# Taking x2's normalisation, transposes and logits one conv chunk later in a fused decoder layer

## What was changed

Only the order of the list of the first stage changes. On VectorE, norm1 (x2's normalisation) goes behind xbc1. On TensorE, the transposes of x2 go behind conv chunk 2, the logits behind chunk 3, the key projection behind the first half of z, and the ranks behind the transposes of x. On ScalarE, the copy of the transposed x2 and row_high go behind the work on chunk 2.

```diff
--- before.py
+++ after.py
@@ -292,12 +292,12 @@
         SCHEDULE = (
             ("load_x", -1), ("load_ctx", 0), ("load_w1", 1), ("dt", 0),
             ("conv0", 0), ("gate_T1", 1), ("silu0", 0), ("xbc0", 0), ("gate_T_out", 1),
-            ("conv1", 0), ("norm1", 2), ("mixed", 1), ("silu1", 0), ("xbc1", 0), ("res1", 1),
-            ("x2_T", 2), ("x2_T_out", 2), ("w2_high", 2), ("w2_low", 2), ("conv2", 0), ("silu2", 0), ("row_high", 2), ("xbc2", 0),
-            ("logits", 2), ("conv3", 0), ("split_x", -1), ("top", 2), ("silu3", 0), ("k", 1), ("norm0", 1),
-            ("k_out", 1), ("xbc3", 0), ("z0", 0), ("z_tanh0", 0), ("chosen", 2), ("z_gate0", 0),
+            ("conv1", 0), ("mixed", 1), ("silu1", 0), ("xbc1", 0), ("norm1", 2), ("res1", 1),
+            ("w2_high", 2), ("w2_low", 2), ("conv2", 0), ("silu2", 0), ("xbc2", 0), ("x2_T", 2), ("x2_T_out", 2),
+            ("row_high", 2), ("conv3", 0), ("split_x", -1), ("logits", 2), ("top", 2), ("silu3", 0), ("norm0", 1),
+            ("z0", 0), ("k", 1), ("k_out", 1), ("xbc3", 0), ("z_tanh0", 0), ("chosen", 2), ("z_gate0", 0),
             ("v", 1), ("z1", 0), ("z_tanh1", 0), ("z_gate1", 0), ("seg0", 0), ("decay0", 0), ("seg1", 0),
-            ("decay1", 0), ("ranks", 2), ("top_exp", 2), ("v_out", 1), ("turn_x", 0), ("xdt", 0), ("slots", 2),
+            ("decay1", 0), ("top_exp", 2), ("v_out", 1), ("turn_x", 0), ("xdt", 0), ("ranks", 2), ("slots", 2),
             ("weight", 2), ("x1_T", 1), ("x1_T_out", 1), ("cb", 0), ("cb_masked", 0),
             ("q", 1), ("q_out", 1), ("seg2", 0), ("seg3", 0), ("mix0", 0), ("y0", 0), ("mix1", 0), ("y1", 0),
             ("w1_high", 1), ("positions", 2), ("decay2", 0), ("mix2", 0), ("scores", 1), ("decay3", 0),
```

## The computation

```python
def _layernorm(x, axis=-1, eps=1e-05):
    m = jnp.mean(x, axis=axis, keepdims=True)
    v = jnp.var(x, axis=axis, keepdims=True)
    return (x - m) / jnp.sqrt(v + eps)
...
    # mixer
    zxbcdt = jnp.einsum('bld,ed->ble', x, in_proj_w)
    z = zxbcdt[..., :D_INNER]
    xBC = zxbcdt[..., D_INNER:D_INNER + CONV_DIM]
    dt = zxbcdt[..., D_INNER + CONV_DIM:]
    xBC_c = lax.conv_general_dilated(xBC.transpose(0, 2, 1), conv_w, ...)
    xBC = jax.nn.silu((xBC_c + conv_b[None, :, None]).transpose(0, 2, 1))
    ...
    _, y_seq = lax.scan(step, state0, inputs)
    y = y + x_part * D_full
    y = y * jax.nn.silu(z)
    y = y * jax.lax.rsqrt(jnp.mean(y * y, axis=-1, keepdims=True) + EPS) * norm_w
    return jnp.einsum('ble,de->bld', y, out_proj_w)
...
    # cross-attention
    scores = jnp.einsum('bqh,bkh->bqk', Q, K)
    attn = jax.nn.softmax(scores, axis=-1) * norm_fact
    return jnp.einsum('bqk,bkh->bqh', attn, V)
...
    # experts
    logits = -dist2 + jnp.einsum('bld,ed->ble', x, rw) + rb
    topv, topi = jax.lax.top_k(logits, TOP_K)
    w = jax.nn.softmax(topv, axis=-1)
    hidden = jax.nn.gelu(jnp.einsum('bld,efd->blef', x, w1) + b1, approximate=False)
    exp_out = jnp.einsum('blef,edf->bled', hidden, w2) + b2
...
    x = _layernorm(x + mixer(x))
    x = _layernorm(x + attention(x, ctx_1024))
    x = _layernorm(x + experts(x))
```

## Where the time went without the edit

| what | value |
|---|---|
| median of 3 runs | 681.75 us (681.51 to 683.68) |
| profiled execution | 683.18 us, span 681.3 us |
| TensorE (PE) busy | 537.7 us, 79% |
| VectorE (DVE) busy | 466.2 us, 68% |
| GpSimd (POOL) busy | 407.1 us, 60% |
| ScalarE (ACT) busy | 356.8 us, 52% |

### One profiled run, no edit

The page is one execution under the profiler, slowest core; times in us unless marked ns, Lnnn a source line. Parts: engine busy times, 40 slices in busy tenths (PEclk is TensorE's granted clock), DMA queues, the critical chain, the costliest instruction groups (busy, mean ns, idle before and its releaser), DMA issues.

```text
span 681.3 us, 17490 instructions
## 1 busy us (share of the span) xinstructions
PE 537.7 (79%) x5099; PEld 472.2 (69%) x5100; DVE 466.2 (68%) x1217; ACT 356.8 (52%) x802; POOL 407.1 (60%) x438
## 2 busy tenths in 40 slices
PE   3999999899999999953208999999999999992000
PEld 3878888777777787742107889889899899892000
DVE  1855687687878787873815787787787787782675
ACT  0445565465656565632206667667667667670133
POOL 5233245768686868667762665665565566664564
PEclk9999999899999999975557999999999999997555
DMA  7021122323232322222583322232232223222894
GB/s 259 16 56 57 48 72 75 96 81 100 77 105 73 105 68 82 64 74 78 114 123 75 83 79 65 79 87 71 72 89 72 80 74 85 81 63 65 232 279 136
DMA packets 82581, 62.83 MB, mean 92 GB/s; under 512 B 14506, under 2 KB 72498, under 8 KB 82417
## 3 DMA queue, kind: packets, MB, share of 16 engines
q1 hardware_dynamic: 62498, 39.68, 21.7%
q0 software_dynamic: 9280, 17.08, 8.1%
q10 hardware_dynamic: 10768, 5.66, 3.4%
HBM read 38.99 MB, written 25.46 MB: 95 GB/s over the span
## 4 chain that ended last, share of the span: by engine, by line
PE 53%; DVE 13%; POOL 13%; issue 12%; DMA 5%; ACT 2%; SPq 1%; POOLq 0%; ACTq 0%; DVEq 0%
POOL rows_dram L580 9%; PE bank L1257 8%; PE bank L1258 8%; PE bank L1259 8%; PE bank L1504 6%; PE bank L1503 6%; PE bank L1505 5%; DMA arena<-parts_dram 3%; PE bank L1477 3%; POOL rstd L551 2%; PE bank L1265 2%; PE bank L1507 1%; PE bank L1349 1%; DMA arena<-in_xT_dram 1%; DVE x L966 1%
## 5 line engine op out<-in xcount | busy, mean ns | idle before, releaser
L599 POOL DMA_INDIRECT parts_dram<-arena x160 | 159.5, 997 | 109.6 <-issue 60.5
L776 ACT ACTIVATE arena<-bank,b_s 128x256 f32<-128x256 f32 x320 | 132.5, 465 | 73.1 <-DVE arena L1171 61.6
L580 POOL DMA_INDIRECT rows_dram<-rows,pos x128 | 131.0, 1023 | 60.4 <-issue 35.3
L1503 PE MATMUL bank<-w,arena 128*128 x640 | 122.9, 220 | 1.8 <-DVE arena L1171 1.8
L1504 PE MATMUL bank<-w,arena 128*128 x640 | 122.2, 220 | 0.0
L1505 PE MATMUL bank<-w,arena 128*128 x640 | 121.7, 219 | 0.0
L1257 PE MATMUL bank<-arena,w_hi 128*128 128x256 f16 x320 | 88.3, 276 | 0.4
L1259 PE MATMUL bank<-arena,w_hi 128*128 128x256 f16 x320 | 88.1, 275 | 0.0
L1258 PE MATMUL bank<-arena,w_lo 128*128 128x256 f16 x320 | 88.1, 275 | 0.0
L1180 DVE TENSOR_TENSOR arena<-bank,arena 128x256 f32<-128x256 f32 x80 | 33.9, 424 | 59.6 <-PE bank L1505 59.6
L1503 PEld LDWEIGHTS bank<-w,arena 128*128 128x128 f16 x640 | 62.5, 98 | 6.9 <-issue 4.4
(11 more groups left out here) (223 smaller groups left out, 1322.9 us busy)
## 6 DMA issues: line engine op xcount, KB each, us to landing
arena<-rows_dram SPq DMA_DIRECT2D x80, 130.0 KB, 2.3
arena<-parts_dram SPq DMA_DIRECT2D x32, 256.0 KB, 5.0
w_stage<-in_w1T_dram SPq DMA_DIRECT2D x16, 256.0 KB, 3.8
w_stage<-in_w2T_dram SPq DMA_DIRECT2D x16, 256.0 KB, 3.0
parts_dram<-arena POOLq DMA_INDIRECT x160
arena<-in_xT_dram SPq DMA_DIRECT2D x4, 512.0 KB, 6.9
xT_g<-in_xT_dram SPq DMA_DIRECT2D x8, 256.0 KB, 3.8
arena<-in_x_dram SPq DMA_DIRECT2D x8, 256.0 KB, 3.0
```

The lines of the kernel that those rows point to most:

```text
L580: pool.indirect_dma_start(rows_dram, bass.IndirectOffsetOnAxis(ap=pos[p][:, n:n + 1], axis=0), rows[p][:, t, k, :], None).then_inc(sem(f"r ...
L599: pool.indirect_dma_start(parts_dram, bass.IndirectOffsetOnAxis(ap=dst, axis=0), y_s[b % Y_RING][:, i, :], None, bounds_check=limit, oob_i ...
L776: act.activation(hid[p][:, f, :], hb[:, (f % 2) * STEP:(f % 2 + 1) * STEP], ACT.Gelu, bias=b1_s[:, bass.ds(ex, 1), f:f + 1].rearrange("p e ...
L1503: mm(ps, h[:, f, 1, rows_of_i], w2[:, 0, :], start=(f == 0), stop=False)
```

## Measured

The edit cost 0.64% of the run time.

The changed kernel takes 685.72 us (median of 17 runs, 683.51 to 690.78) against 681.62 us before (17 runs, 680.28 to 684.92): a ratio of 1.0064, interval 1.0045 to 1.0082. It is slower; 677.8 us was forecast, and the range ended at 682.5. The profiled execution of after took 688.75 us (span 686.9 us, 5.6 us more than before), which is near the upper end of its runs, so its trace shows more of the loss than the median does.

A forecast was written before the change was run, and what follows sets the result against it. The prediction took TensorE to bound the first stage, with VectorE nearly full too. Winning 0.5 us in each of five settled iterations and 1.5 us in the first looped one, about 4 us, gave 677.8 us, range 673.5 to 682.5.

The forecast's parts named there:

- What bounds the stage: TensorE, with VectorE "nearly full too": First stage: TensorE almost never idle, its regular hole before x2's transposes 17.8 us in 7 waits; VectorE nearly full.
- 2.7 us of conv cover the 1.18 us hole: TensorE before x2's transposes: a conv chunk of 2.7 us placed ahead covers the settled iteration's 1.18 us wait.
- 0.5 us won in each of five settled iterations: TensorE, settled iterations: of about 1.2 us of hole each, 0.5 us counted as won in each of five.
- VectorE hands back a part of what TensorE wins: VectorE, normalisation behind xbc1, ahead of residual, weight split and xbc2: part of TensorE's gain returns as longer mix waits.
- 1.5 us won in the first looped iteration: TensorE, first looped iteration: conv covers the 2.48 us hole before x2's transposes, 1.5 us counted as won.
- The normalisation overlaps GpSimd's spreading less and gets shorter: VectorE's x2 normalisation, 2.56 us against x1's 1.27: starting later, it should be shorter by up to 1.3 us.
- The strongest way to the other side, 685 us, by logits that come later than VectorE is ready: Normalisation stays 2.56 us, logits late: mix some 0.5 us later in six iterations, about 685 us; slower given 0.13.

## Looking back

### Why the prediction was wrong

The main cause: the hole in front of x2's transposes was closed, but the logits behind it were moved behind a second conv chunk, and they, not TensorE's own idle time, decide when the iteration goes on. VectorE takes up the logits, chooses, makes the gates of z and the mix; TensorE's outputs wait for the mix. From the output projection to the logits a settled iteration took 8.55 to 8.61 us before and takes 8.87 to 8.93 now, with TensorE working all that time; from the logits to the outputs 10.9 to 11.0 us before and 10.8 now, where GpSimd's split of x, told of below, doesn't stretch it; from the outputs to the next projection 14.7 to 14.8 us in both kernels. So TensorE waits later instead: 7.3 us for the normalised x2 in five iterations before (2.48, 1.18, 1.23, 1.16 and 1.22), and now 13.7 us in six iterations in front of the transposes of x, for VectorE's gates of z. A settled iteration takes 34.48 us, against 34.25 to 34.48 before. Over five iterations the stretch up to the logits is 0.5 us longer (44.82 against 44.30 us).

What makes the kernel measurably slower is added to that, between the logits and the outputs (59.62 against 54.03 us in the profiled execution): VectorE's row_low (the lower half of the row that is sent), or x1's normalisation, now meets GpSimd's split of x (a subtraction of 1.27 us) and takes about 1.1 or 0.7 us longer, in three iterations of one trace and two of another, and behind the holes that this makes TensorE's clock falls to half speed in four of the five (the kernel before has one such fall, behind its hole of 2.48 us in the first looped iteration). In one trace an iteration with such a hole and the clock at half took 37.42 us, in another one with the same hole and the full clock 34.83. With the split alone moved out of the way the changed kernel took 683.77 us, a ratio of 1.0014 (0.9997 to 1.0031), and the same move on the kernel before gained nothing that could be measured (0.9987, 0.9966 to 1.0007).

- *What bounds the stage: TensorE, with VectorE "nearly full too".* This step failed. TensorE's hole did lie on the path before, but the path goes on through VectorE, from the logits to the mix. The outputs need that mix, and they start 19.50 us behind the output projection before, 19.72 after, and 19.65 with the gates put ahead of the choice, although TensorE's holes lie elsewhere in each. That last run split the holes of 1.69 and 0.34 us into four pieces of 1.85 us and left the iteration at 34.47 us.
- *2.7 us of conv cover the 1.18 us hole.* Right: no wait is left there in any iteration with a conv.
- *0.5 us won in each of five settled iterations.* Wrong in sign: about 0.2 us lost in a settled iteration (19.72 - 19.50); and the trace before has four settled iterations with the hole, not five. What failed is that the move of the logits was priced at nothing in the sum. With x2's normalisation and transposes alone moved and the logits left in front of conv chunk 3, VectorE took them up at 8.12 to 8.38 us in the settled iterations, 0.2 to 0.5 us earlier than before, which is nearly what was counted; behind chunk 3 they come at 8.87 to 8.93. The logits behind chunk 3 alone, with the normalisation where it was (the routing half of the change), gave a hole of 1.7 to 2.0 us in front of the transposes of x and 691.98 us. The kernel with the normalisation and transposes alone moved took 686.07 us all the same, because in each of five iterations an instruction of VectorE was stretched by about 1 us beside GpSimd's split.
- *VectorE hands back a part of what TensorE wins.* It handed back all. The normalisation used time in which VectorE had nothing else to do, ahead of xbc1; behind xbc1 it leaves that time empty (VectorE's idle time there 2.59 us), and the logits behind conv chunk 3 bring waits of VectorE for TensorE of 0.6 to 1.6 us in five of six iterations. Over five iterations VectorE lost 9.3 us of waiting for the root and gained 5.7 + 4.3 = 10.0 us of other waits.
- *1.5 us won in the first looped iteration.* Mis-sized: 37.09 to 36.63 us, 0.5 us. VectorE took up the logits 2.2 us earlier there (9.16 against 11.37 us), and most of that went again when x1's normalisation met the split; with the split moved in both kernels this iteration took 34.60 us, against 36.36. The iteration ahead of it was left out of the sum: it had neither hole before, and now has one of 1.78 us and is 33.67 - 32.13 = 1.5 us longer.
- *The normalisation overlaps GpSimd's spreading less and gets shorter.* Right in the settled iterations, 1.10 instead of 2.56 us (2.67 in the first looped one), but there xbc1 took over the overlap: 0.9 to 1.6 us instead of 0.68. And the instructions behind it met the split of x, for which the prediction has no term.
- *The strongest way to the other side, 685 us, by logits that come later than VectorE is ready.* That is what happened, but not by its price: the normalisation didn't stay at 2.56 us, and the delay of the outputs is 0.2 us, not 0.5. The rest is iteration 2, the collisions and the clock behind them, which nothing in the prediction looked for.

Still open is the exact share of the collisions. In the first trace they and the clock explain 2.94 us of the slowest iteration (0.35 and 2.59, by the second trace); by the medians, moving the split away gave 0.8 to 2 us, and the intervals of the second comparison of the changed kernel (1.0011 to 1.0072) and of the run with the split moved (0.9997 to 1.0031) overlap. Open, too, is whether the late normalisation with the logits left in front of chunk 3 and the split out of the way would be faster than the kernel before; it was not run.

### What to carry to other kernels

When a hole of the busiest engine is to be covered by moving its work, follow the path from that work through the other engines to where the busiest engine next needs their result: if the moved work comes later on that path, the hole only moves. Look also at what the old place filled: here the normalisation left 2.59 us of VectorE's time empty behind it. And look at what the shifted instructions will newly run beside: 0.3 us of shift were enough to put a 0.68 us VectorE instruction behind a 1.27 us one of GpSimd.

### What the runs showed of the hardware

- VectorE's row_low (float32 and float16 in, SBUF to SBUF) took 1.83 us instead of 0.68 when GpSimd's subtraction started at the same moment, ending 0.56 us behind it. Started 0.30 us earlier it kept 0.68 us, and the subtraction took 1.51 instead of 1.27 us. The Trainium skill's page "SBUF — State Buffer" ("SBUF: two separate sides") says that the first to start holds the ports to its end; both rows agree.
- Small VectorE instructions were stretched by 0.8 to 1.0 us: a 128x16 float32 subtraction took 1.15 us instead of 0.15 beside the same GpSimd subtraction, and a 128x16 bf16 addition 0.98 us beside two selects of GpSimd, 0.17 behind them.
- TensorE's granted clock fell from 1.00 to 0.5 (1.2 GHz) for about 6 us behind a hole of 2.85 us; that iteration took 2.59 us longer than one of another trace with the same hole and the clock at 1.00. The length of the hole alone didn't decide: the clock stayed at 1.00 behind the 2.85 us of that other trace, and fell behind one of 1.79 us in a third.
